# Products of the last LSTM steps dealt over the gaps, and one early reduction on GpSimd

## What was changed

A reduction over partitions of a cleared column, whose result nothing reads, is put on GpSimd ahead of the affine select that makes the identity matrix. In the main loop l1(r + 1) goes behind z, l0 and the x3 products. In the last iteration and in the 8 steps after it, the order of z, base, low rank, recurrence, l1 and gate products is a new one, and VectorE and ScalarE follow it. The wait for the last sum of the recurrence moves from the gate products of step 120 to those of step 121.

```diff
+        no_max = sb("no_max", [P, 1])
@@ gpsimd
             nc.gpsimd.memset(cell[:], 0.0).then_inc(consts_ready, 1)
+            pool.wait_ge(consts_ready, 1)
+            nc.gpsimd.partition_all_reduce(no_max[:], cell[:, 0:1], P, MAX)
             pool.wait_ge(ident_cleared, 1)
             nc.gpsimd.affine_select(out=ident[:], in_=ident[:], ...
@@ scalar, last iteration
                 zm_high(a1)
+                lstm(t + 1)
+                rnn(r + 1)
                 low_rank_share(a1)
                 x3_high(a1)
-                lstm(t + 1)
-                rnn(r + 1)
@@ scalar, last 8 steps
                 lstm(t)
-                if t % STEPS == 1 and t < T - STEPS:
+                if t == T - LAG * STEPS:
                     zm_high(TILES - 1)
-                if t % STEPS == 2 and t < T - STEPS:
+                if t == T - LAG * STEPS + 2:
                     low_rank_share(TILES - 1)
                     x3_high(TILES - 1)
@@ vector, before and in the main loop
             gate_scales(1)
+            xs_low(LAG + 1)
             dve.wait_ge(ld_b3, 16 * KC * GATES)
             ...
                 lstm_sums(t)
-                if i == LAG:
-                    xs_low(c)
                 lstm_cell(t)
@@ vector, last iteration: x3_first(a1) from ahead of step t + 1 to behind it,
   x3_low(a1) from ahead of step t + 2 to behind it
@@ vector, last 8 steps
                 lstm_gates(t)
+                if t == T - LAG * STEPS + 2:
+                    x3_first(TILES - 1)
                 lstm_out(t)
-                if t % STEPS == 1 and t < T - STEPS:
+                if t == T - LAG * STEPS:
                     mask_z(TILES - 1)
                     zm_low(TILES - 1)
-                if t % STEPS == 2 and t < T - STEPS:
-                    x3_first(TILES - 1)
+                if t == T - LAG * STEPS + 2:
                     x3_low(TILES - 1)
@@ tensor, gates_x
                     if t == LATE:
                         pe.wait_ge(l0_scaled, TILES)
+                    if t == LATE + 1:
                         pe.wait_ge(rnn_turned_ready, T)
@@ tensor, main loop
                 lstm(t)
                 rnn(r)
-                l1(r + 1)
                 z(a1)
                 l0(c)
                 x3_base(a1, range(KC))
                 x3_low_rank(a1)
+                l1(r + 1)
                 lstm(t + 1)
                 rnn(r + 1)
@@ tensor, last iteration
                 lstm(t)
                 rnn(r)
-                l1(r + 1)
                 z(a1)
                 x3_base(a1, range(KC))
+                lstm(t + 1)
                 x3_low_rank(a1)
-                lstm(t + 1)
+                l1(r + 1)
                 rnn(r + 1)
-                l1(r + 2)
                 gates_x(t + 2)
                 lstm(t + 2)
+                l1(r + 2)
+                rnn(r + 2)
                 gates_x(t + 3)
-                rnn(r + 2)
+                lstm(t + 3)
                 l1(r + 3)
-                lstm(t + 3)
                 rnn(r + 3)
                 gates_x(t + 4)
@@ tensor, last 8 steps
                 lstm(t)
+                if t == T - LAG * STEPS + 1:
+                    x3_base(TILES - 1, range(KC))
+                if t == T - LAG * STEPS + 2:
+                    x3_low_rank(TILES - 1)
                 if t + 1 < T:
                     gates_x(t + 1)
-                if t % STEPS == 1 and t < T - STEPS:
+                if t == T - LAG * STEPS:
                     z(TILES - 1)
-                    x3_base(TILES - 1, range(KC))
-                if t % STEPS == 2 and t < T - STEPS:
-                    x3_low_rank(TILES - 1)
```

More of the change, by code:

```diff
@@ L1376, in _ @@
                 gate_scales(i)
-                x3_first(a1)
                 lstm_sums(t + 1)
@@ L1383, in _ @@
                 lstm_out(t + 1)
-                x3_low(a1)
+                x3_first(a1)
                 lstm_sums(t + 2)
@@ L1390, in _ @@
                 lstm_out(t + 2)
+                x3_low(a1)
                 lstm_sums(t + 3)
```

## What the kernel has to compute

```python
# L0: modulated dense
ys = y / sqrt(512);  d = rsqrt((ys*ys) @ (W0*W0) + 1e-8)
x = x + ((x * ys[:, None, :]) @ W0) * d[:, None, :]
# L1: plain recurrence over t, h0 = y
h = tanh(h @ Wh1 + x_t @ Wx1 + b1);            x_t = x_t + h
# L2: dense with a low rank share that y makes (rank 8)
ab = gelu(layernorm(y) @ w1 + b1) @ w2 + b2    # -> a, b: (32, 512, 8) each
x = x + x @ (base + a @ b^T)
# L3: LSTM over t, h0 = y, c0 = 0
i, f, o, g = split(x_t @ Wx3 + h @ Wh3 + b3)
c = sig(f)*c + sig(i)*tanh(g);  h = sig(o)*tanh(c);  x_t = x_t + h
```

## The kernel as it stood

| | |
|---|---|
| median of 3 runs | 1153.49 us |
| the profiled execution, its span | 1152.67 us, 1150.9 us |
| TensorE (PE) busy | 1097.7 us, 95% |
| VectorE (DVE) busy | 883.5 us, 77% |
| ScalarE (ACT) busy | 429.6 us, 37% |
| GpSimd (POOL) busy | 15.7 us, 1% |
| chain that ended last | PE 91%, DVE 5%, issue 3% |
| DMA busy, first four of 40 slices (tenths) | 9, 9, 7, 3 |
| mean granted TensorE clock | 0.992 |

### Its profile

One profiled execution on the slowest core, in us unless ns is written; L12 is line 12 of the kernel. 1 busy time (PEld: TensorE's weight loads), 2 busy tenths in 40 slices (PEclk: granted clock), 3 DMA queues, 4 the chain that ended last, 5 costly groups with the idle time before them and its releaser, 6 DMA issues.

```text
span 1150.9 us, 67044 instructions
## 1 busy us (share of the span) xinstructions
PE 1097.7 (95%) x30972; PEld 751.6 (65%) x30972; DVE 883.5 (77%) x2788; ACT 429.6 (37%) x1034; POOL 15.7 (1%) x47
## 2 busy tenths in 40 slices
PE   3778999999999999999999999999999999999987
PEld 1545676676666666766666666666666666666687
DVE  5779877777878777778787777878777778776666
ACT  4786333333333333333333333333333333333322
POOL 0000000000000000000000000000000000000000
PEclk9889999999999999999999999999999999999999
DMA  9973000000000000000000000000000000000000
GB/s 337 404 288 110 12 14 22 22 22 22 22 22 5 22 22 22 22 22 22 22 4 22 22 23 22 23 22 13 12 22 22 22 22 22 13 4 13 13 14 22
DMA packets 24649, 52.04 MB, mean 45 GB/s; under 512 B 4160, under 2 KB 4288, under 8 KB 23344
## 3 DMA queue, kind: packets, MB, share of 16 engines
q1 hardware_dynamic: 23936, 47.49, 11.7%
q10 hardware_dynamic: 432, 0.26, 0.1%
HBM read 39.36 MB, written 8.39 MB: 41 GB/s over the span
## 4 chain that ended last, share of the span: by engine, by line
PE 91%; DVE 5%; issue 3%; ACT 1%; POOL 0%; DVEq 0%; ACTq 0%; POOLq 0%
PE ps_gates L1538 56%; PE ps_l L1477 8%; PE ps_rnn L1584 7%; PE ps_l L1584 7%; PE ps_x L1477 7%; PE ps_lr L1477 2%; PE ps_l L1538 2%; PE ps_z L1507 1%; DVE big L829 1%; PE ps_gates L1446 0%; DVE gates_ring L1103 0%; DVE w_lo L829 0%; DVE base_lo L829 0%; ACT rows L517 0%; DVE rnn_turned L924 0%
## 5 line engine op out<-in xcount | busy, mean ns | idle before, releaser
L1538 PE MATMUL ps_gates<-big,rows 128*32 128x512 f16 (+1 forms) x6144 | 358.7, 372 | 3.2 <-DVE rnn_turned L924 1.8
L1538 PE MATMUL ps_gates<-big,lstm_h 128*32 128x512 f16 (+1 forms) x6144 | 344.1, 373 | 1.5 <-DVE lstm_h L1136 1.5
L1538 PEld LDWEIGHTS ps_gates<-big,lstm_h 128*32 128x32 f16 x6144 | 160.8, 97 | 154.7 <-DVE lstm_h L1136 2.5
L1538 PEld LDWEIGHTS ps_gates<-big,rows 128*32 128x32 f16 x6144 | 162.5, 97 | 141.7 <-issue 4.3
L1103 DVE SCALAR_TENSOR_TENSOR gates_ring<-ps_gates,tile_un,rows 128x256 f32<-128x256 f32 x248 | 109.0, 480 | 83.7 <-PE ps_gates L1538 83.6
L655 ACT ACTIVATE gates_ring<-gates_ring 128x256 f32<-128x256 f32 x128 | 53.4, 417 | 245.3 <-DVE gates_ring L1103 245.3
L1477 PE MATMUL ps_l<-xs,w_hi 128*128 128x128 f16 x1024 | 83.6, 225 | 10.4 <-issue 6.2
L1477 PE MATMUL ps_x<-x,base_hi 128*128 128x128 f16 x1024 | 78.1, 219 | 0.0
L1477 PEld LDWEIGHTS ps_l<-xs,w_hi 128*128 128x128 f16 x1024 | 64.9, 101 | 14.2 <-issue 7.6
L1088 DVE SCALAR_TENSOR_TENSOR late<-ps_x,tile_un,rows 128x512 f32<-128x512 f32 (+1 forms) x33 | 24.1, 734 | 60.1 <-ACT rows L517 60.0
L517 ACT ACTIVATE xs<-xsT,tile_s 128x512 f16<-128x512 f32 x32 | 23.1, 721 | 114.9 <-DVE xsT L842 111.3
(11 more groups left out here) (214 smaller groups left out, 1745.1 us busy)
## 6 DMA issues: line engine op xcount, KB each, us to landing
ring<-in_hw SPq DMA_DIRECT2D x16, 1024.0 KB, 12.2
xT_sb<-in_xT SPq DMA_DIRECT2D x32, 256.0 KB, 3.2
outT<-late SPq DMA_DIRECT2D x32, 256.0 KB, 2.1
big<-in_wx SPq DMA_DIRECT2D x5, 1024.0 KB, 14.0
big<-in_wh SPq DMA_DIRECT2D x5, 1024.0 KB, 14.7
big<-in_w SPq DMA_DIRECT2D x1, 1024.0 KB, 5.9
big<-in_hw SPq DMA_DIRECT2D x1, 1024.0 KB, 13.6
late<-in_base SPq DMA_DIRECT2D x1, 1024.0 KB, 14.8
```

Source lines behind the costliest of these rows:

```text
L1538: last = nc.tensor.matmul(by_chunk_of_gate(bank[B * j:B * j + B, columns]), of_step, tile_columns(w, j)[:, gates], start=start, stop=stop, ...
```

## Forecast, written ahead of the run

The prediction took TensorE to set the time after the opening, with gains only where it waits for something moved: 3.8 us at the end plus 0.3 at the start, together 4.1, giving 1149.4 us, range 1147.3 to 1151.5.

## Measured

Run time went down by 1.6%.

The kernel went from 1153.59 us (median of 4 runs, 1152.67 to 1155.17) to 1134.85 us (median of 4, 1134.57 to 1136.01): ratio 0.9839, 95% interval 0.9823 to 0.9855. That is 18.7 us, where 4.1 were forecast. The profiled executions have spans of 1150.9 and 1133.1 us, 17.8 us apart.

A forecast was written before the change was run, and what follows sets the result against it.

The forecast's parts named there:

- three terms: Forecast gains by stretch of the kernel: main loop nothing, opening 0.3 us, end 3.8 us.
- Main loop, forecast 0: 29 iterations: TensorE busy 139.24 of 140 us, so moving l1 only reorders work without a gap; gain nothing.
- the list of gaps: TensorE's three waits at the end that the change moves: rnn_turned 1.8 us, lstm_h 1.5, zm 0.5.
- Opening, forecast 0.3 us: Start: one GpSimd code load may serve both waits, but VectorE idled only 0.66 us before the maximum; gain 0.3 us.
- the transfers, which I had named: Opening: transfers are saturated up to about 70 us, one reason for counting only 0.3 us there.
- End, forecast 3.8 us: Last steps: TensorE's waits for the last turned recurrence sum, lstm_h and zm go, 1.8 + 1.5 + 0.5 us.
- Slower, given 3 in 100: Opening: affine select evicts the reduction's code, a third load of some 7.5 us delays every scale: 1157.2 us; chance 0.03.

The follow-up runs named there:

- run 256: No follow-up run: words of "at the rate of the dense run 256 rows last only 1.6 us", where 256 counts rows of TensorE, so no change or time belongs to it.
- The three parts alone: Early reduction alone, l1 move alone, and new layout of last iteration and last 8 steps alone, each against the kernel before: ratios 0.9950, 0.9957, 0.9966.

## Review

### Why the prediction was right at the end and wrong in the loop and in the opening

The forecast was 1149.4 us, faster by 4.1; it became 1134.85, faster by 18.7. The direction was right, and one of three terms. The main cause of the outcome is the main loop, which was put at nothing: before the change TensorE waited there ten times for its own instructions. With l1 moved behind the x3 products and nothing else changed, these gaps (6.2 us listed) vanish and 29 iterations take 951.2 us instead of 958.6. The opening gave 5.3 us and the end 4.4.

**Main loop, forecast 0, came out at 8.1 us: the step that failed.** I took "busy for 139.24 of 140 us" to mean that the order of TensorE's work cannot matter, and left the waits on issue out of the list of gaps, though the same list of waits showed 6.2 us of them, the largest entry in it. The 0.76 us that are missing in those 140 make 5.2 us over the 958.6 of the loop, more than the whole forecast. The gaps came in every third iteration, 99.3 us apart, always a few products into l0, right behind recurrence, l1 and z: 144 matmuls, each with its weight load, in 1.8 us (508.64 to 510.48).

Three runs bear on the cause. With l1 behind the x3 products the longest such run is 96 matmuls, and no gap is left. With l1 between z and l0 the run is still 144 long, the ten gaps are there, and the kernel is no faster (ratio 1.0014). With 64 short products put in ahead of the loop, which itself stayed as it was, the gaps moved to other products of z and l0 and the kernel was slower (ratio 1.0028). So a gap needs two things, a dense run and a place in the stream of instructions that comes round at a fixed count. The packet ahead of a gap started 2.2 to 3.2 us before the gap's end, and at the rate of the dense run 256 rows last only 1.6 us, an estimate from the 144 pairs in 1.84 us. In the gate products (48 in 2.59 us) they last 6.9 us.

The Trainium skill says in "Runtime: NRT & Kernel Launch", section "Instruction fetch mechanics", that each engine's instructions arrive in blocks of 16 KiB, which are 256 instructions, over a DMA queue of its own, and that crossing a block's end is mostly hidden. The trace agrees with the block: queue q8, kind instruction, has 242 packets of 16,384 bytes, and in the five traces that have gaps in the loop all 61 that are listed stand behind the 192nd or 193rd of 256 rows of TensorE (loads, products, waits). Each ends 1.2 to 1.6 us after a packet had landed. So in this loop the fetch was not hidden: it cost 8.1 us.

By the Trainium skill's figure of 256 in that section, as an estimate: if three iterations are nearly whole blocks, ends come round every 256/3 instructions, 42.7 pairs of load and matmul, and 64 pairs more move them by 21.3 pairs, from l0's 3rd product to z's 30th, and the next one to l0's 25th. The first gap in z was measured ahead of its 30th, those in l0 ahead of the 24th to 29th. So two such places in three iterations gave a gap, where it had been one, and the kernel had 18 gaps in place of ten. How few products a run must have to be safe stays open: with 96 the same place was passed as early as 1.39 us after its packet had landed, which is within the 1.2 to 1.6 us of the gaps.

**A part of that: xs_low.** With l1 alone moved, a new wait of 0.7 us on VectorE's xs (the input of l0) comes up in the first iteration, as l0 is earlier. The whole change makes the low part of xs ahead of the gate sums, and has no such wait. I gave this move no term.

**Opening, forecast 0.3 us, came out at 5.3 us: mis-sized, because a wrong premise stood under it.** I read the two waits of GpSimd, 10.8 and 7.5 us, as loads of code, which the rows MODIFY_POOL_CONFIG at the start of each bear out, and forecast that one of the two would stay. Both went: the new reduction starts at 1.20 us and the affine select at 1.43. With the early reduction as the only change the kernel took 1146.07 us against 1151.52, 5.45 less. GpSimd keeps its code from one execution to the next. Before the change each execution loaded the code of the affine select, and then that of the reduction, and so ended with the wrong one for its own start. After it, one code serves both, and the next execution finds it. With one add that needs other code put behind the last reduction of the changed kernel, the next execution's first reduction started at 11.84 us behind a wait of 10.78, and the time rose from 1134.9 to 1139.3 us (by the ratios to before, 6.0 us). In that run one load is left, which is what I had forecast, and the gate products of step 0 start at 105.45 us against 104.10 before: the small value that I gave to a single load was about right. I judged the gain by the 0.66 us for which VectorE waited for the first maximum. But VectorE was that late because it had waited 11.2 us for the identity matrix before, and both waits of GpSimd stood in the chain that ended last (10.66 and 5.39 us of it). With both loads gone the 11.2 us became 0.9. The Trainium skill, in "GPSIMD Engine Reference", section "Instruction dispatch", puts the load at a first call to freshly loaded code at about 6 us, with no instruction that shows; the traces had 6.4 to 7.5 us ahead of the first reduction and 10.8 to 12.4 us at the start, and the measurement decides. That only 5.3 us of the 14 us by which the first maximum is earlier arrive is the work of the transfers, which I had named: the DMA share is 1.00 or more from 10 to 70 us in both kernels, and the second l0 waits for a share of Wx3 that lands at 32.9 us.

**End, forecast 3.8 us, came out at 4.4 us in the two traces and at 4.6 us with that part alone: right.** The waits on rnn_turned (1.8), lstm_h (twice 0.75) and zm (0.5) are all gone, and no wait on another engine came in their place. The sum was 0.6 to 0.8 us short because a listed wait leaves out the modelled tail of the product ahead of it: from start to start, less the usual distance, the four are 4.6 us.

**Slower, given 3 in 100, as the affine select might throw the reduction's code out again: no third load came.** The affine select behind the reduction starts at once, at 1.43 us, and no further MODIFY_POOL_CONFIG row follows.

The three parts alone give ratios of 0.9950, 0.9957 and 0.9966, together 0.9873, where the whole has 0.9839. The wait on xs is 0.7 of the missing 3.9 us. The rest can be the openings, which differ between runs (gate products of step 0 at 104.10 to 107.13 us in the five traces that have both loads), and it is about what the intervals of the four ratios allow together; which of the two it is, is not shown. In the traces the three places add up to the whole 17.8 us.

### What to carry to other kernels

When TensorE is at 99%, look at what its last per cent waits for: waits on "issue" that return at a fixed distance can be its instruction stream. Count the rows between them, and compare their ends with the landings of the instruction queue's packets. Here they went away when a run of very short matmuls (144 pairs in 1.8 us) was broken up by longer ones (no gap was left in the loop with 96). And add up waits from start to start: a listed wait came out some 0.2 us short each time. On GpSimd, count the changes of code around the whole program and across its end, as it runs again and again: an instruction whose code is also in the set that another one needs should stand behind it, and nothing else should come last. Ahead of a term of 0 for a stretch, ask how the stretch would look in the trace if it were not 0.

### What the runs showed of the hardware

- A load of code on GpSimd costs 10.8 to 12.4 us at the start and 6.4 to 7.5 us ahead of the first reduction, and no time that shows when that code is already there from the execution before. One instruction at the end of a kernel made the first reduction of the next execution 10.6 us later.
- TensorE can run dry of instructions: gaps of 0.2 to 1.2 us in or behind a run of 144 load and matmul pairs in 1.8 us, always at the same place of 256 instructions, ending 1.2 to 1.6 us after a 16,384-byte packet had landed. 64 pairs ahead of the loop shift them. Through the whole loop that was 0.8% of its time.
- The mean busy share hides this: 99.3% against 100% in a window of 100 us.
